# Six context loads into spare weight buffers, other loads at later tiles, and the next stage's first rows normalised earlier, in a two-layer decoder on one core

### What does this kernel compute?

```python
def _L0_ffn_ref(x, Wr, W1, b1, Wo, bo, gamma, beta):
    expert_idx = argmax(softmax(x @ Wr.T))            # 8 experts, one per row
    for e in range(E):
        inter = inter + (expert_idx == e) * gelu(x @ W1[e] + b1[e])   # 256 -> 1024
    y = inter @ Wo + bo + x
    return layernorm(y) * gamma + beta
def _L1_attn_ref(x, gamma, Wq, Wkv, Wo):
    xn = layernorm(x, gamma)                          # queries from xn, keys and values from x
    ...
def _L1_xattn_ref(q, k, v, mask, ...):                # k = v = ctx
    score = einsum('bhqd,bhkd->bhqk', Q, K) / dk
    attn = where(mask, -inf, score)
    ctx = einsum('bhqk,bhkd->bhqd', attn, V)
    ...
x = x + _L0_ffn_ref(_layernorm(x), ...)
x = x + _L1_attn_ref(_layernorm(x), ...)
x = x + _L1_xattn_ref(_layernorm(x), ctx_1024, ctx_1024, ...)
```

### Which lines change?

Contexts 6 to 9 are loaded at tiles 6 to 9 instead of 0 to 3, and the score mask at tile 11 instead of 1; the flags taken from it are computed at tiles 15 to 18 instead of 4 to 7. Contexts 10 to 15 are loaded into the three weight buffers, two to a buffer, each pair when the expansion of tile 18, 19 or 20 has read its weights; the column of ones beside each context is written by VectorE. The multiplications of these contexts read those buffers. The first eight normalised rows of `l1_attention` (four sequences, two scales) are computed one by one within the loop of the mixing, after a wait for the deviations, and the block itself no longer normalises or waits for them.

```diff
+    SPARE = EARLY + 4
...
+        def spare_tile(n):
+            return TILES - 3 + (n - SPARE) // 2
+
+        def spare_rows(n):
+            at = (n - SPARE) % 2 * F
+            flat = w1[0:CT, spare_tile(n) % 3].rearrange("p c f -> p (c f)")
+            return flat[:, at:at + NC * (D + 1)].rearrange("p (t d) -> p t d", d=D + 1)
+
+        def context_rows(n):
+            return context[:, n % 4] if n < SPARE else spare_rows(n)
...
                     load_weights(i + 3)
-                if i == 1:
-                    sp.dma_start(masked[:], A["score_mask"].rearrange("b s n -> s b n")).then_inc(mask_w, 16)
-                if i < 4:
-                    load_context(EARLY + i)
-                elif i == 4:
+                if i == 4:
                     for part, source in next_w.loads(A):
                         sp.dma_start(part, source).then_inc(next_w_w, 16)
+                elif 6 <= i < 10:
+                    load_context(EARLY + i - 6)
+                elif i == 11:
+                    sp.dma_start(masked[:], A["score_mask"].rearrange("b s n -> s b n")).then_inc(mask_w, 16)
+                elif i >= TILES - 3:
+                    sp.wait_ge(hT_done, 2 * i + 2)
+                    for n in range(SPARE, B):
+                        if spare_tile(n) == i:
+                            sp.dma_start(spare_rows(n)[:, :, 0:D], A["ctx"][n].rearrange("(c p) d -> p c d", p=CT)
+                                         ).then_inc(spare_w[i % 3], 16)
                 if i >= 1:
                     store_tile(i - 1)
             store_tile(TILES - 1)
-            for n in range(EARLY + 4, B):
-                load_context(n)
...
                     split_tile(i + 1)
+                if i >= TILES - 3:
+                    dve.wait_ge(hT_done, 2 * i + 2)
+                    for n in range(SPARE, B):
+                        if spare_tile(n) == i:
+                            nc.vector.memset(spare_rows(n)[:, :, D:D + 1], 1.0).then_inc(spare_ones, 1)
                 residual(i)
                 normalise(i)
-                if 4 <= i < 8:
-                    find_masked(i - 4)
+                if 15 <= i < 19:
+                    find_masked(i - 15)
...
+            def normalise_first(j):
+                row = j % QB
+                scale = (rstd2, rstd)[j // QB]
+                nc.vector.tensor_scalar(first_rows[:, (1 - j // QB) * QB + row, :], x[:, row, :], mv[:, row, 0:1],
+                                        scale[:, row:row + 1], ALU.subtract, ALU.mult)
+
             take_key_sums(1)
             take_gram_k(EARLY)
+            dve.wait_ge(rstd_step, 8)
             for n in range(EARLY + 1, B):
                 take_gram_k(n)
                 take_mix(n - 1)
+                if n - EARLY - 1 < 2 * QB:
+                    normalise_first(n - EARLY - 1)
             take_mix(B - 1)
...
             def multiply_context(n, parts):
                 if parts[0] == 0:
-                    since(pe, context_w[n % 4], 16 * (n // 4))
+                    if n < SPARE:
+                        since(pe, context_w[n % 4], 16 * (n // 4))
+                    else:
+                        pe.wait_ge(spare_w[spare_tile(n) % 3], 32)
+                        pe.wait_ge(spare_ones, n - SPARE + 1)
...
                 def norm(q):
-                    if q >= 1:
-                        dve.wait_ge(inT_done, q * 2)
+                    dve.wait_ge(inT_done, q * 2)
...
-                norm(0)
                 for q in range(Q):
...
                 def transpose_inputs(q, n):
-                    pe.wait_ge(norm_ready, q * 2 * QB + (n + 1) * QB)
                     if q >= 1:
+                        pe.wait_ge(norm_ready, (q - 1) * 2 * QB + (n + 1) * QB)
                         pe.wait_ge(act_step, in_step(q - 1, 0 if n == 0 else 2))
```

More of the change, by code:

```diff
@@ L1214, in l0_experts @@
     EARLY = 6
+    SPARE = EARLY + 4
     BULK = B - 2
     GN = B - EARLY
+    QB = 4
     mv, half, rstd, rstd2 = norms
@@ L1241, in l0_experts @@
         z_var, z_rstd = ph.sb("z_var", [128, 2]), ph.sb("z_rstd", [128, 2])
-        y = x1
+        y = first_rows = x1
         context, wk, wv = gram_in.context, gram_in.wk, gram_in.wv
@@ L1275, in l0_experts @@
         context_w = [ph.sem("context_w0"), ph.sem("context_w1"), ph.sem("context_w2"), ph.sem("context_w3")]
+        spare_w = [ph.sem("spare_w0"), ph.sem("spare_w1"), ph.sem("spare_w2")]
+        spare_ones = ph.sem("spare_ones")
         gram_done, gram_ready = ph.sem("gram_done"), ph.sem("gram_ready")
@@ L1643, in multiply_context @@
                     for t in range(NC):
-                        done = nc.tensor.matmul(hT_ps[:, 2 * (n % 2) + c, 0:D + 1], context[:, n % 4, t, c * 128:(c + 1) * 128],
-                                                context[:, n % 4, t, :], start=(t == 0), stop=(t == NC - 1))
+                        done = nc.tensor.matmul(hT_ps[:, 2 * (n % 2) + c, 0:D + 1],
+                                                context_rows(n)[:, t, c * 128:(c + 1) * 128],
+                                                context_rows(n)[:, t, :], start=(t == 0), stop=(t == NC - 1))
                 if parts[-1] == KC - 1:
```

### Where does the old version spend its time?

One profiled execution on the slowest core, in us unless ns is written; L12 is line 12 of the kernel. 1 busy time (PEld: TensorE's weight loads), 2 busy tenths in 40 slices (PEclk: granted clock), 3 DMA queues, 4 the chain that ended last, 5 costly groups with the idle time before them and its releaser, 6 DMA issues. The chain is left out here.

```text
span 1713.0 us, 33366 instructions
## 1 busy us (share of the span) xinstructions
PE 1622.8 (95%) x11462; PEld 1309.2 (76%) x11462; DVE 1100.7 (64%) x2578; ACT 800.7 (47%) x2227; POOL 552.0 (32%) x589
## 2 busy tenths in 40 slices
PE   6999899999999999999999998899988999987998
PEld 5877678787878878778878777799967867765775
DVE  5466467666676666676766664456445388848796
ACT  2255344554544544545445441355412467753442
POOL 1022223333333333333333343335350033345200
PEclk9999999999999999999999998899999999999998
DMA  3100210000000000000001004486330000010000
GB/s 103 41 18 1 92 37 11 11 10 7 3 10 10 10 10 10 0 10 10 10 10 41 24 2 145 117 257 201 109 97 21 1 26 1 1 61 1 1 22 22
DMA packets 48808, 67.45 MB, mean 39 GB/s; under 512 B 11826, under 2 KB 42770, under 8 KB 46034
## 3 DMA queue, kind: packets, MB, share of 16 engines
q1 hardware_dynamic: 47186, 62.66, 11.8%
q0 software_dynamic: 1536, 3.67, 0.7%
HBM read 57.02 MB, written 9.31 MB: 39 GB/s over the span
## 5 line engine op out<-in xcount | busy, mean ns | idle before, releaser
L709 POOL TENSOR_TENSOR l0x_p<-l0x_p,l0x_inv 112x488 f32<-112x488 f32 x256 | 261.9, 1044 | 424.1 <-DVE l0x_inv L806 422.9
L934 ACT ACTIVATE l0x_p<-l0x_s,l0x_low 112x488 f32<-112x488 f32 x256 | 177.9, 696 | 254.6 <-DVE l0x_low L795 225.9
L795 DVE CUSTOM_DVE_ANT_0 l0x_s<-l0x_score_ps,l0x_bias 112x488 f32<-112x488 f32 x256 | 160.2, 663 | 94.5 <-PE l0x_score_ps L1081 85.7
L1089 PEld LDWEIGHTS l0x_pT_ps<-ident,l0x_p 112*122 112x122 f32 x1024 | 99.0, 138 | 45.5 <-issue 39.0
L1102 PE MATMUL l0x_oT_ps<-l0x_pT,l0x_v 122*64 122x112 f32 x2048 | 127.2, 266 | 7.0 <-ACT l0x_pT L940 6.1
L1102 PEld LDWEIGHTS l0x_oT_ps<-l0x_pT,l0x_v 122*64 122x64 f32 x2048 | 99.6, 137 | 42.6 <-issue 32.0
L1089 PE MATMUL l0x_pT_ps<-ident,l0x_p 112*122 112x112 f32 x1024 | 126.6, 266 | 0.7 <-POOL l0x_p L709 0.6
L782 DVE TENSOR_TENSOR l0x_kT_lo<-l0x_proj_ps,l0x_kT_hi 128x488 fp32r<-128x488 f32 x128 | 84.2, 667 | 62.0 <-ACT l0x_kT_hi L924 62.0
L1037 PE MATMUL l0x_proj_ps<-l0x_kvT_hi,l0x_wkv_hi 128*128 128x488 f32 x256 | 104.5, 408 | 2.9 <-DVE l0x_kvT_lo L770 2.9
L1046 PE MATMUL l0x_proj_ps<-l0x_wkv_hi,l0x_kvT_hi 128*122 128x512 f32 x256 | 104.9, 410 | 0.0
L1048 PE MATMUL l0x_proj_ps<-l0x_wkv_hi,l0x_kvT_lo 128*122 128x512 f32 x256 | 100.9, 394 | 0.0
(11 more groups left out here) (402 smaller groups left out, 4121.4 us busy)
## 6 DMA issues: line engine op xcount, KB each, us to landing
l0f_w<-in_l0f_w SPq DMA_DIRECT2D x21, 1024.0 KB
l0x_c_in<-in_ctx SPq DMA_DIRECT2D x16, 375.0 KB
l1x_gram_context<-in_ctx SPq DMA_DIRECT2D x16, 375.0 KB
sorted_x<-l0x_zeros SPq DMA_DIRECT2D x1, 2816.0 KB, 15.6
l0f_xs<-sorted_x SPq DMA_DIRECT2D x21, 128.0 KB, 2.1
sorted_y<-l0f_z SPq DMA_DIRECT2D x21, 128.0 KB, 1.7
l0x_wkv<-in_l0x_wkv SPq DMA_DIRECT2D x2, 1024.0 KB, 9.5
x<-in_x SPq DMA_DIRECT2D x4, 448.0 KB, 8.3
```

What stands on the lines that cost most here:

```text
L709: nc.gpsimd.tensor_tensor(p[:, i % 2, a, :], p[:, i % 2, a, :], inv[:, i % 2, a:a + 1].broadcast_to([S, KEYS]), ALU.mult).then_inc(pn_read ...
L795: nc.vector.tensor_tensor_reduce(s_sb[:, h % 2, :], score_ps[0:S, h % 2, 0:KEYS], bias[:], -SCALE, 3.4e38, ALU.add, ALU.min, low[:, h:h + ...
L934: nc.scalar.activation(p[:, h // 2 % 2, h % 2, :], s_sb[:, h % 2, :], ACT.Exp, scale=-1.0, bias=low[:, h:h + 1], accum_out=total[:, h:h + ...
L1089: done = nc.tensor.transpose(pT_ps[0:KT, a, t * S:(t + 1) * S], p[:, i % 2, a, t * KT:(t + 1) * KT], ident[0:S, 0:S])
```

### How fast was the old version?

| | |
|---|---|
| time, median of 3 | 1706.41 us (1706.38 to 1715.8) |
| profiled execution, its own time | 1714.85 us |
| profiled execution, span | 1713.0 us |
| TensorE matmul busy | 1622.8 us (95%) |
| VectorE busy | 1100.7 us (64%) |
| ScalarE busy | 800.7 us (47%) |
| GpSimd busy | 552.0 us (32%) |
| mean granted TensorE clock | 0.978 |
| read from HBM, written | 57.02 MB, 9.31 MB |

### Faster or slower?

Run time went down by 1.1%.

The kernel after took 1690.11 us (median, 1688.02 to 1691.22), the kernel before 1708.63 us beside it (1706.38 to 1715.8): a ratio of 0.9886 with a 95% interval of 0.9864 to 0.9907. Run again beside other kernels it took 1690.67 us against 1706.93 us, a ratio of 0.991 (0.9882 to 0.9937). So the change takes off 15 to 19 us, 0.9 to 1.1%, where 10.0 us were forecast.

A forecast was written before the change was run, and what follows sets the result against it. TensorE was taken to bound the tiles, and context loads to pace the ten contexts behind them. The terms 3.5 + 5.0 + 1.5 = 10.0 us off 1706.4 gave 1696.4 us, range 1690 to 1702.5 us.

The forecast's parts named there:

- Early tiles: Early expert tiles: moving context and mask loads removes a 3.22 us wait and 2.38 us of slow expansion; 3.5 us counted.
- Behind the last tile: Ten contexts after the last tile, paced by their loads: VectorE's first mixing step comes 5.0 us sooner, 1275.61 to about 1270.6.
- has its last statistics at 1270.01 + 0.36: Behind the last tile: VectorE, in order, finishes its statistics then, limiting the gain to 5.0 us against TensorE's 5.5.
- the four contexts of a row of 10.59 us: Behind the last tile: four already loaded contexts take 2.65 us each; ten would end near 1266.2 instead of 1271.8.
- Next stage: Start of next block: TensorE's 2.88 us wait for the first four normalised rows shrinks by about 1.5 us.
- The way to slower: Tiles 6 to 9: contexts queue behind weights, each delaying next rows, four times 5.6 us; 1722 us; over 1% slower: 0.03.

### Why was the prediction right in direction and too small?

The change made the kernel 15 to 19 us faster, a ratio of 0.9886 (0.9864 to 0.9907), where 10.0 us were forecast. The cause is the three effects that were forecast, and two of them were sized too small; the largest is that the stage behind the last tile became 8.0 us shorter. Each shows in the trace, and each part alone, put into the kernel before, made it faster, by an interval that holds what its trace shows: 3 to 11 us with only the early loads moved (6.1 in the trace), 6 to 12 with only the last six contexts in the weight buffers (8.1), 1 to 7 with only the first rows normalised in the mixing (about 1.5).

**Early tiles: the forecast read 5.6 us and counted 3.5.** A wait of TensorE for a tile's rows (3.22 us) and a slow expansion behind it (2.38 us more) were to go, and the step that lowered them to 3.5 was "the profiled execution is 8.4 us longer than the median, so it may hold a stall that the timed ones lack". Most of that excess was elsewhere: 5.3 us lay ahead of the tiles, where VectorE waited up to 6.90 us in the first mixing. A wait for the tile's rows is in every trace of a kernel with the early loads in place; the stretch of the tiles was 5.0 to 6.4 us longer in them (before, only the weight buffers used, only the rows normalised) than with the loads moved (135.8 us each time). An excess of the profiled execution has to be found before a term is made smaller for it. Of the loads, the contexts are the main cause: put back alone they cost 5.7 us in the trace and 2.9 us in the median of the times, and the mask alone nothing.

**Behind the last tile: forecast 5.0 us, measured 7.5 to 8.0.** The first step of the mixing was to come 5.0 us sooner; behind the end of the tiles it came 7.5 us sooner, and the next block 8.0. The step that failed was that VectorE "has its last statistics at 1270.01 + 0.36", taken as fixed. That VectorE and not TensorE then sets the start of the mixing was right: with one context less behind the tiles it started at the same 31 us behind them. But the statistics wait for the rows that GpSimd gathers, and the gathers had been slowed by the context loads that the change takes away: 9.56 us from the first gather to the first add before, 6.64 us after. With six loads put back that nothing reads it was 9.63 us, and the mixing started 2.74 us later; that is the missing part. While the gathers ran, the core moved 159 GB/s before and 78 GB/s after, and 158 GB/s with the unread loads. The Trainium skill's page "DMA: Bandwidth & Descriptors", section "Queues, rings and completion order", says that each DMA engine takes packets from its queues in turn. By that rule loads on one queue lengthen transfers on another, and the trace agrees: from a gather's issue to its landing it took 2.7 us after and 4.0 us with the unread loads (medians). GpSimd's rows do not show it, since most gathers' rows take 0.93 to 0.95 us either way. The Trainium skill's page "Perfetto Trace Analysis", section "DMA Instruction — SWDGE (GPSIMD)", says that such a row ends when the descriptors have been written, not when the data has landed; by that, and by the rows here, the landing has to be read from the view of the transfers or from who waits for it.

The forecast also took the four contexts of a row of 10.59 us for the first four; the row began at its window's edge and the tiles had ended 2.6 us earlier. This cost nothing, because VectorE was the later of the two.

**Next stage: forecast 1.5 us, measured 1.5.** TensorE's wait for the first normalised rows was to shrink by that much, with the rows made in gaps of the mixing. The normalisations fit into VectorE's gaps (0.66 us per context before, 0.33 after, the pace staying at 2.62 us), and TensorE's wait went from 2.88 to 1.44 us. Taken out of the kernel after, this part cost 1.8 to 2.3 us by the medians and 0.3 to 4.4 us by the ratios; the stage itself took about 1.5 us more in the traces without it.

**The way to slower did not come.** The strongest rival was that the contexts, moved to tiles 6 to 9, would make the next tile's rows late there. Beside the weights of those tiles they made no row late: no expansion there took more than 3.74 us, and the tiles kept 6.66 us each.

The sum by the traces, 6.1 + 8.0 + 1.5 = 15.6 us, is within the interval of the second measurement (10.8 to 20.1 us) and just short of that of the first (15.9 to 23.2). What stays open is the rest up to the first measurement's 18.5 us, which no part was seen to hold and the second measurement (15.4 us by its ratio) did not repeat; why the same loads beside the weights delay rows at the first tiles and not at tiles 6 to 9; and why VectorE waited in the first mixing in that one execution of the kernel before.

### What carries over to other kernels?

When a change takes transfers away, ask not only who waited for them but which other transfers ran beside them: here that second part was 2.7 of the 7.5 us by which the mixing came sooner. When the profiled execution is longer than the timed ones, look for where before discounting any row. And time that is freed on TensorE in front of another engine's chain buys nothing until that chain is shortened too: here one context less behind the tiles left the start of the mixing at 31 us, and the longer wait lowered TensorE's clock.

### What did the runs show of the hardware?

- Gathers by GpSimd (16, of 112 rows each) beside loads of 375 KB on another queue: the first four had landed 9.6 us behind the first issue, and 6.6 us without the loads, at an unchanged issue of one per 1.25 us. From issue to landing a gather took 2.7 us without the loads and 4.0 us with unread ones beside it (medians).
- TensorE's clock fell in some waits and not in others of about the same length. The expansion took 6.12 us behind a wait of 3.22 us (granted clock 0.57 over it, its lower level of 1.2 GHz for most of that) and 5.06 us behind one of 2.68 us, but 3.74 us at the full clock (2.4 GHz) behind one of 3.16 us in the kernel with only the rows normalised early, and behind the 1.23 to 1.78 us waits of the kernel with only the contexts put back.
- On SyncE's queue a load or store that took long to issue held up what came behind it: the context load right behind the load of the mask took 6.62 to 7.09 us to issue in three traces, stores of tiles behind weights and contexts 1.88 to 4.60 us, against 0.33 to 0.37 us for both up to tile 9 of the kernel after, and the next tile's rows were issued only after them.
- The part of the program ahead of the experts, the same in all these kernels, ended at 1037 to 1040 us in most profiled executions and at 1047.23 us in one.
